# Adding the first layer's masks by 64-row matmuls, with two gate buffers

## The diff under test

The masks are stored as two halves of 64 rows, each twice (on partitions 0 to 63 and 64 to 127). A score step adds its mask by four matmuls of 64 rows: for each half, one on the lower rows of the array into the first bank and one on the upper rows into the second, with a stationary tile that places 64 mask rows in the lower or the upper half of the 128 output rows. The masks of the cross steps go by 64 rows too, in place of 16, one on each half of the array. There are two gate buffers in place of three. The scheduler's cost table is the same.

```diff
-GATES = 3
+GATES = 2
...
-        ident_bf = sb("ident_bf", [P, P], BF16)
+        pick = sb("pick", [P, P + P // 2], BF16)
...
-        maskq = sb("maskq", [P, TC, S], BF16)
-        maskk = sb("maskk", [P, TC, S], BF16)
-        kbias_row = sb("kbias_row", [B, CTXP], BF16)
+        maskq = sb("maskq", [P, 2, TC * S], BF16)
+        maskk = sb("maskk", [P, 2, TC * S], BF16)
+        kbias_row = sb("kbias_row", [P, CTXP], BF16)
...
-                    dve.tensor_copy(ident_bf[:, :], ident[:, :])
-                    dve.tensor_scalar(maskq[:, :, :], mask_u8[:, :, :], -1.0, MASKED, ALU.add, ALU.mult)
-                    dve.tensor_scalar(maskk[:, :, :], maskT_u8[:, :, :], -1.0, MASKED, ALU.add, ALU.mult)
-                    dve.tensor_scalar(kbias_row[:, 0:CTX], krow_u8[:, :], -1.0, MASKED, ALU.add, ALU.mult)
+                    dve.wait_ge(init_done, 1)
+                    for t in range(2):
+                        here = slice(64 * t, 64 * t + 64)
+                        dve.tensor_copy(pick[here, 64:P], ident[here, here])
+                        dve.tensor_scalar(kbias_row[64 * t:64 * t + B, 0:CTX], krow_u8[:, :], -1.0, MASKED, ALU.add, ALU.mult)
+                        for half in range(2):
+                            rows = slice(64 * half, 64 * half + 64)
+                            for dst, src in ((maskq, mask_u8), (maskk, maskT_u8)):
+                                dve.tensor_scalar(dst[here, half, :], src[rows, :, :].rearrange("p c k -> p (c k)"),
+                                                  -1.0, MASKED, ALU.add, ALU.mult)
...
+                def add_mask(buf, mask):
+
+                    for half in range(2):
+                        for t in range(2):
+                            rows, first = slice(64 * t, 64 * t + 64), 64 - 64 * half
+                            pe.matmul(buf[:, t, :], pick[rows, first:first + P], mask[rows, half, :],
+                                      start=half == 0, stop=False, skip_group_check=True)
...
-                            for t in range(2):
-                                pe.matmul(buf[:, t, :], ident_bf[:, :], maskq[:, :, :].rearrange("p c k -> p (c k)"),
-                                          start=True, stop=False, skip_group_check=True)
+                            add_mask(buf, maskq)
...
-                            row = kbias_row[:, :].unsqueeze(1).to_broadcast([B, 4, CTXP])
                             for t in range(2):
+                                rows = slice(64 * t, 64 * t + 64)
+                                row = kbias_row[rows, :].unsqueeze(1).to_broadcast([64, 4, CTXP])
                                 pe.matmul(buf[:, t, 0:4 * CTXP].rearrange("p (r k) -> p r k", r=4),
-                                          ident_bf[0:B, st.seq:st.seq + 1].to_broadcast([B, P]), row,
+                                          pick[rows, 64 + st.seq:65 + st.seq].to_broadcast([64, P]), row,
                                           start=True, stop=False, skip_group_check=True)
...
-                            for t in range(2):
-                                pe.matmul(buf[:, t, :], ident_bf[:, :], maskk[:, :, :].rearrange("p c q -> p (c q)"),
-                                          start=True, stop=False, skip_group_check=True)
+                            add_mask(buf, maskk)
```

More of the change, by code:

```diff
@@ L521, in prepare @@
                 eng.memset(gen[b][:, :], 0.0)
+            eng.memset(pick[:, :], 0.0)
             eng.memset(kbias_row[:, :], 0.0).then_inc(init_done, 1)
```

## What the kernel has to compute

```python
# first layer, per sequence (sh_*, sc_*, g_* come from cond_global @ adaLN_W + adaLN_b)
s = jnp.einsum('bqhd,bkhd->bhqk', q, k) * scale
s = jnp.where(mask, s, jnp.finfo(s.dtype).min)
a = jax.nn.softmax(s, axis=-1)
...
x = x + g_msa * self_out          # self-attention, attn_mask
x = x + g_x * cross               # cross-attention, cond_kv_mask
x = x + g_mlp * mlp_out           # mlp
# second layer: cross; third: x + gate_a * self, x + cross, x + gate_m * mlp; fourth: self, cross, mlp without gates
```

## The kernel as it stood

| what | value |
|---|---|
| time, median of three runs | 3075.63 us (3061.51 to 3076.68) |
| the profiled execution | 3086.77 us, span 3085.0 us |
| TensorE matmul busy | 2930.1 us, 95% of the span |
| VectorE, ScalarE, GpSimd busy | 60%, 48%, 9% |
| chain that ended last | TensorE 76%, VectorE 11%, DMA 5% |
| row masks (L1076), column masks (L1115) | 108.6 to 952.8 us, 124.4 to 983.5 us |
| loads of gates | 80, median 3.1 us to landing |
| GpSimd's waits for a gate | 58.5 us in 16 |

### One profiled run, no edit

One profiled execution on the slowest core, in us unless ns is written; L12 is line 12 of the kernel. 1 busy time (PEld: TensorE's weight loads), 2 busy tenths in 40 slices (PEclk: granted clock), 3 DMA queues, 4 the chain that ended last, 5 costly groups with the idle time before them and its releaser, 6 DMA issues.

```text
span 3085.0 us, 56897 instructions
## 1 busy us (share of the span) xinstructions
PE 2930.1 (95%) x20989; PEld 2064.4 (67%) x21058; DVE 1848.4 (60%) x4659; ACT 1485.6 (48%) x2325; POOL 290.2 (9%) x340
## 2 busy tenths in 40 slices
PE   6889999999999989998899999999989999999999
PEld 5455666666666766665667777777757677766777
DVE  2567555665455356666455666665657676767652
ACT  0324644543444535544445555555554556464654
POOL 0000000000001121110111112111000000000000
PEclk9989999999899999897889999999989999999999
DMA  4444333333332265662434434343335433343420
GB/s 140 137 138 147 95 99 93 122 96 104 87 96 89 73 196 177 178 193 86 158 104 126 123 122 134 118 144 97 107 104 167 144 111 121 110 127 98 130 76 18
DMA packets 279143, 369.34 MB, mean 120 GB/s; under 512 B 32458, under 2 KB 158218, under 8 KB 278556
## 3 DMA queue, kind: packets, MB, share of 16 engines
q1 hardware_dynamic: 246620, 318.63, 34.5%
q10 hardware_dynamic: 32256, 47.07, 4.3%
HBM read 224.49 MB, written 110.97 MB: 109 GB/s over the span
## 4 chain that ended last, share of the span: by engine, by line
PE 76%; DVE 11%; DMA 5%; issue 3%; ACT 2%; SPq 1%; POOL 0%; ACTq 0%; DVEq 0%; POOLq 0%
PE gen L1196 11%; PE gen L1059 10%; PE gen L1145 9%; PE gen L1187 9%; PE gen L1024 9%; DVE row_max L1484 6%; PE score L1120 5%; PE score L1094 4%; PE score L1081 3%; PE gen L1156 3%; PE gen L1033 2%; PE score L1126 2%; PE score L1115 2%; PE gen L1103 2%; PE score L1076 2%
## 5 line engine op out<-in xcount | busy, mean ns | idle before, releaser
L1306 ACT ACTIVATE probs<-score 128x1024 f32<-128x1024 f32 (+1 forms) x576 | 572.5, 1024 | 416.6 <-PE score L1120 268.9
L1484 DVE TENSOR_REDUCE row_max<-score 128x4 f32<-128x1024 f32 (+1 forms) x640 | 651.7, 1048 | 179.9 <-PE score L1081 96.7
L1196 PE MATMUL gen<-w_w,hT 128*128 128x256 f32 x1536 | 367.5, 394 | 4.5 <-ACT hT L1328 2.5
L1187 PE MATMUL gen<-xnT,w_w 128*128 128x256 f32 x1536 | 367.6, 386 | 2.3 <-ACT hT L1328 1.1
L1338 POOL TENSOR_TENSOR rstd<-var_eps,minus_half 128x2 f32<-128x2 f32 x160 | 113.1, 707 | 2398.2 <-DVE var_eps L1381 2397.1
L1196 PEld LDWEIGHTS gen<-w_w,hT 128*128 128x128 f32 x1536 | 293.9, 196 | 59.8 <-issue 14.7
L1187 PEld LDWEIGHTS gen<-xnT,w_w 128*128 128x128 f32 x1536 | 281.4, 191 | 48.9 <-issue 8.5
L1313 ACT COPY oT<-gen 128x512 f32<-128x512 f32 x224 | 131.3, 589 | 231.5 <-PE gen L1145 227.1
L1328 ACT ACTIVATE hT<-gen,b_b 128x256 f32<-128x256 f32 x384 | 160.3, 473 | 155.9 <-PE gen L1187 154.6
L1251 ACT ACTIVATE xnT<-gen,mod_all 128x256 f32<-128x256 f32 x288 | 147.2, 568 | 157.6 <-PE gen L1033 157.5
L1081 PEld LDWEIGHTS score<-k_self,q_stack 64*128 64x128 f32 x1536 | 116.6, 192 | 141.4 <-issue 138.8
(11 more groups left out here) (137 smaller groups left out, 4293.5 us busy)
## 6 DMA issues: line engine op xcount, KB each, us to landing
q_stack<-parts_scratch SPq DMA_DIRECT2D x336, 256.0 KB, 3.7
parts_scratch<-parts ACTq DMA_DIRECT2D x160, 256.0 KB, 2.6
parts_scratch<-parts SPq DMA_DIRECT2D x160, 256.0 KB, 2.8
k_self<-parts_scratch SPq DMA_DIRECT2D x144, 256.0 KB, 4.1
q_stack<-zeros_scratch SPq DMA_DIRECT2D x112, 256.0 KB, 3.9
q_stack<-maxT SPq DMA_DIRECT2D x224, 128.0 KB, 2.7
k_cross<-parts_scratch SPq DMA_DIRECT2D x192, 78.0 KB, 2.5
x_scratch<-x SPq DMA_DIRECT2D x48, 256.0 KB, 3.2
```

The source lines that it names most:

```text
L1187: mm = pe.matmul(buf[:, i * S:i * S + S], w["w1"][:, fc, col:col + P], xnT[s][:, fc, :], start=fc == 0, stop=fc == FC - 1)
L1196: mm = pe.matmul(buf[:, 0:D], hT[:, j, c * P:c * P + P], w["w2"][:, j, :], start=j == 0, stop=j == FFC - 1)
L1306: act.activation(probs[st.probs][0:keys, :, :], score[st.fill.buf][0:keys, :, :].rearrange("p a (r q) -> p (a r) q", r=2), ACT.Exp, bias=k ...
L1484: dve.tensor_reduce(dst, src, AX_X, ALU.max).then_inc(max_done[b], 1)
```

## Forecast, written ahead of the run

The prediction took TensorE's queue to bound the first layer. It summed 16 us for self steps and 8 us for cross steps, less about 4 for gate buffers: 20 us off 3075.63, so 3056 us, range 3025 to 3100.

## Measured

The edit saved 2.7% of the run time.

The changed kernel takes 2987.09 us (median of four runs, 2984.22 to 2995.48) against 3073.74 us before (four runs): a ratio of 0.9732 with a 95% interval of 0.9699 to 0.9765, or 87 us less. The forecast was 3056 us, in a range of 3025 to 3100. In the two profiled executions, which lie 101 us apart, the last cross mask starts at 1045.2 us before and at 964.1 us now: 81 us of their difference lie in the first layer. The other 20 us come behind it, where no masks are; from 1060 to 1600 us the granted clock was 0.87 before and is 0.91 now.

What follows compares the result with a forecast made beforehand.

Steps and rivals of the forecast that it cites:

- TensorE sets the pace in the first layer: First layer, up to about 1000 us: TensorE busy 198.49 of 200 us from 620 us, so queue time saved shortens the span.
- The 64-row mask matmuls overlap in pairs, so columns cost the same: Masked self steps: four 64-row mask matmuls cost what two whole-array ones cost, so nothing is saved in columns.
- A change of tiling: Masked self steps, array between whole and halves: both changes cost about 0.17 us, saving 16 us over about 96 of 256 steps.
- masked self step right behind another score step: First layer: three of eight masked self steps read, about 96 of 256, each saving about 0.17 us.
- a step between whole-array work on both sides: Masked self steps, first layer: the change only moves ahead of the masks, so nothing is saved.
- the 0.43 us from the first score to the next operation: Masked self step before the change: time read from the first score matmul to the operation behind the scores.
- 0.46 us for the masks: Masked self step: two intervals of 0.23 us between mask matmul starts, leaving about 0.08 us for the change to halves.
- Cross masks: Cross steps, first layer: masks run as an overlapping pair save some 0.13 us each, 8 us over 64 steps.
- its main row of the kernel before: Profile row for the stretch from 620 us, read as TensorE busy 198.49 of 200 us.
- Two gate buffers: Static order: loads come later and residuals may wait, a loss of 0 to 10 us; order may fall either way by more.
- feared at 30 us more than before: Strongest way to slower: third sequence's residual waits, gen buffer held, TensorE dry for 5% of 1000 us; time near 3105 us.

## Afterwards

### Why the prediction had the direction right and the size wrong

The change made the kernel 87 us faster, 3073.74 to 2987.09 us (ratio 0.9732, 0.9699 to 0.9765). The main cause is that the first layer's masks now go in by matmuls on 64-row halves of TensorE's array, as the scores behind them do, so that the array no longer changes between whole and halves (its tiling) between a mask and its scores: with the masks put back and only the two gate buffers kept, the kernel took 3059.18 us, so the masks' form is worth 72 of the 87 us. About 48 us of that is time lost in changes of tiling, and some 29 us is clock that the 16-row masks of the cross steps had cost (parts measured one by one, which add up to a few microseconds more than the whole). The granted clock over whole runs agrees: its median was 0.959 before and 0.970 after. As an estimate, 1 less the clock, times the time, makes that 126 and 90 us lost, which leaves about 50 of the 87 us for the rest.

- **TensorE sets the pace in the first layer: right.** It is busy 196.81 of 200 us from 620 us after the change as well, and of the 101 us between the two profiled executions 81 lie ahead of the last cross mask.
- **The 64-row mask matmuls overlap in pairs, so columns cost the same: right.** One lasts 376 ns, four end within 0.60 us.
- **A change of tiling was put at 0.08 us between masks and scores and 0.09 us behind the scores, saved only by a masked self step right behind another score step; 16 us over 256 steps: wrong, in both size and number.** A self step with another masked step behind it fell from 0.96 to 0.68 us, 0.28 and not 0.17 us. One with whole-array work behind it fell from 0.97 to 0.77 us, of which about 0.10 us was lost again between the whole-array work ahead of it and its first mask, where such work ran ahead; a step between whole-array work on both sides had been booked at nothing. The reading that failed was of the score matmuls: I took the 0.43 us from the first score to the next operation as mostly their own work and 0.09 us of change behind them, while two score steps with 64-row masks between them are only 0.68 us apart, masks included. With 0.46 us for the masks, as the prediction had it, that leaves 0.22 us for the scores, and not 0.34. With the self masks alone put back the kernel took 3019.6 us, so this term is 32.5 us. A single zero column over the whole array between masks and scores, against the same column on half of it, cost 45.2 us over 256 steps, 0.18 us a step for the tiling alone; with the clock full in both it was 26.7 us over 160 steps, 0.17 us each. The Trainium skill, "TensorEngine Tiling (Array Packing)", section "Key Properties", says that a change of tiling mode drains the engine; the trace agrees in that a step with the whole-array column took 0.99 us where it had been 0.68 without.
- **Cross masks: 0.13 us over 64 steps, 8 us: too small as well.** The steps fell from 0.93 to 0.51 us behind each other and to 0.61 us ahead of other work. With the cross masks by all 128 rows, which change tiling as the old ones did and take as long, the kernel took 3002.77 us, so the term is 15.7 us. By the step lengths it would be 20 to 27 us; why it is less is open.
- **The clock was in no term of the sum: the step that was missing, some 29 us.** The prediction read its main row of the kernel before, in which the granted clock was 0.92, for the busy time alone. From 560 to 920 us that clock was 0.92 too, with falls to 1.2 GHz in runs of cross steps; after, it is 1.00. With the 16-row cross masks alone put back the kernel took 3031.99 us and the clock was 0.95 there; with masks over 128 rows in the same steps, of the same length, 3002.77 us and 1.00. A clock of 0.95 over 360 us and 0.96 over the next 140 us, as the first of these kernels had it, loses about 18 + 6 = 24 us, an estimate that agrees with the 29 us in size; between the two profiled executions the difference is 22.7 us, all of it ahead of the last cross mask (1002.5 against 979.9 us). The Trainium skill, "TensorE: Matmul & The Clock Gate", Part 1, says that the clock is set by how busy TensorE has been. In these traces its matmuls are listed as busy for all of the 2 us in which the clock falls, so the listed busy share does not tell the two cases apart, and the runs decide.
- **Two gate buffers, booked at a loss of 0 to 10 us, with the order free to fall either way by more, and feared at 30 us more than before: wrong in sign under the old masks.** With three gate buffers made two and nothing else, the kernel took 3059.18 against 3071.21 us (0.9964, 0.9944 to 0.9985). The clock from 560 to 920 us was 0.96 there in place of 0.92, and over whole runs 0.964 in place of 0.959 (medians), which by the estimate above is up to 16 us, so all of the 12 us may be clock. Three gate buffers with the new masks were not tried.

The direction came out right for the reason given, that time came off TensorE's queue in the first layer; three of the sum's terms were too small or of the wrong sign, and the clock was absent from it.

### What to carry to other kernels

Where a small matmul prepares a bank for row-tiled ones, give it their tiling: by its columns alone this change would have had no effect, and the changes of tiling around the masks made it 48 us. Read the price of a change from the distance between two whole steps, with and without it, not from the modelled end of a group. And look at the granted clock also where TensorE is listed as busy throughout: a stretch at 0.92 is worth a look at what kind of matmuls ran ahead of each fall.

### What was not expected of the hardware

Cross steps whose two mask matmuls fill 16 rows of the array, close behind each other, brought falls of the clock to 1.2 GHz, such as one of about 14 us at 702 us of the kernel before, with TensorE listed busy as it began; the same steps with 128-row masks, 0.94 us long, had none from 560 to 920 us. Of the 112 mask rows that were added, 96 hold zeros and 16 a second copy of the mask. Whether it is the few rows or the tiling that goes with them was not separated.

One more matmul of a single column, put between masks and scores on one of the two halves of the array, which changes no tiling, still cost 3010.64 - 2987.09 = 23.6 us over 256 steps, 0.09 us each; where that goes is open.
